# Attention on one core: the last 13 keys as one job per group, three score places, two output banks, one item a turn on each engine

### What does this kernel compute?

```python
def _L0_attn_ref(x, qkv_w, qkv_b, out_w, out_b, rel_pos_emb):   # x: (8, 525, 192), layer-normalised
    scale = HEAD_DIM ** (-0.5)
    qkv = x @ qkv_w.T + qkv_b
    ...
    attn_scores = jnp.einsum('bhtd,bhsd->bhts', q, k)
    rng = jnp.arange(Tx)
    rel_pos = jnp.clip(rng[None, :] - rng[:, None], -MAX_REL, MAX_REL) + MAX_REL   # MAX_REL = 16
    rel_emb = rel_pos_emb[rel_pos]
    rel_scores = jnp.einsum('bhtd,tsd->bhts', q, rel_emb)
    attn = jax.nn.softmax((attn_scores + rel_scores) * scale, axis=-1)
    out = jnp.einsum('bhts,bhsd->bhtd', attn, v)
    out = out.transpose(0, 2, 1, 3).reshape(Bx, Tx, D_MODEL)
    return out @ out_w.T + out_b
```

### What does the change do?

- Scores. A step computes 512 scores into one bank; there are three such places instead of two, and TensorE scores step n + 3 instead of n + 2. The scores of a group's last 13 keys are computed by one new job "K" per group, which VectorE copies to TL and reduces. Queries carry a negative scale, so that the maximum becomes a minimum.
- VectorE. The maximum of a step is a tensor_scalar that takes the minimum with the tail's and accumulates it; it also writes a block of P that the exponential overwrites. The copy of 13 columns per step is gone; a subtraction per group and an exponential of TL per group (ScalarE) come in.
- TensorE. `keep_busy` is gone. O has two banks instead of one, and the transposed blocks have banks of their own.
- Order. Every engine takes one item a turn: TensorE weighs item k - 2, transposes k, scores; ScalarE takes the exponential of step n + 1, then the high part of item k; VectorE takes the low part of item k - 1, then the minimum of step n + 2.
- GpSimd takes from VectorE the third part of queries and keys (`split_d`), the split of the values and the scaling of the layer norms. The stack of the next sequence is loaded part by part, each as soon as its own store has landed.

```diff
--- before
+++ after
...
-    P = sb("P", [128, 3, T], F32)
-    TL = sb("TL", [128, 2, NH2, TAIL], F32)
+    P = sb("P", [128, 3, KT], F32)
+    TL = sb("TL", [128, 4, NH2, TAIL], F32)
+    least_tail = sb("least_tail", [128, 4, NH2], F32)
+    least = sb("least", [128, 4, NH2], F32)
...
-    idle = sb("idle", [128, 128], BF16)
-
-    S = pb("S", [128, 3 * 1024], F32)
-    O = pb("O", [128, 512], F32)
+
+    S = pb("S", [128, 3 * 512], F32)
+    TB = pb("TB", [128, 2 * 512], F32)
     spare = pb("spare", [128, 512], F32)
+    O = pb("O", [128, 2 * 512], F32)
...
-    parts_out = Count(sem("parts_out"), 16 * 3)
+    parts_out = [Count(sem(f"parts_out{s}"), 16) for s in range(3)]
...
+    AT_STEP = {("A", 0): 3, ("A", 1): 4, ("A", 2): 5, ("O", 0): 6, ("O", 1): 7, ("O", 2): 8,
+               ("X", 0): 18, ("X", 1): 19, ("X", 2): 20,
+               ("QK", 0): 22, ("QK", 1): 23, ("QK", 2): 25, ("QK", 3): 26, ("QK", 4): 27, ("QK", 5): 28,
+               ("QK", 6): 29, ("QK", 7): 31,
+               ("D", 0): 32, ("D", 1): 33, ("D", 2): 34, ("D", 3): 35, ("D", 4): 37,
+               ("V", 0): 38, ("V", 1): 39, ("V", 2): 40,
+               ("K", 1): 2, ("K", 2): 9, ("K", 4): 13, ("K", 3): 15, ("K", 5): 16, ("K", 6): 21, ("K", 7): 24,
+               ("K", 8): 30, ("K", 9): 36, ("K", 10): 42, ("K", 0): 48}
...
     def slot(n):
-        return 1024 * (n % 2)
+        return 512 * (n % 3)
 
     def turned_bank(k, rows, cols):
 
-        return S[0:rows, 2048 + 512 * (k % 2):2048 + 512 * (k % 2) + cols]
-
-    def earlier(n, back):
-
-        return n - back
+        return TB[0:rows, 512 * (k % 2):512 * (k % 2) + cols]
...
+    def pe_tail_scores(pe, b, gi, PJ):
+
+        kind, a, i = GROUPS[gi]
+        t0 = 128 * i
+        if gi == 0:
+            pe.wait_ge(stack_in[0].sem, stack_in[0].at(b, 16 * 18 - 1))
+        if gi == NQ:
+            pe.wait_ge(zt_in.sem, zt_in.at(b, 16 * PACK - 1))
+            pe.wait_ge(tail_stack.sem, tail_stack.at(b, PACK - 1))
+        if kind == "T":
+            for x, h in enumerate(range(PACK * a, PACK * (a + 1))):
+                nc.tensor.matmul(PJ[:, 0:TAIL], QZ[:, h, :], QKS[:, KLO, h, KT:T], start=(x == 0), stop=False)
+            return nc.tensor.matmul(PJ[:, 0:TAIL], ident[:, :], Z[:, band_tile(gi), REL:REL + TAIL],
+                                    start=False, stop=True)
+        if i == NQ - 1:
+            band_loaded(pe, b, gi)
+        for h6 in range(NH2):
+            h, out = a * NH2 + h6, PJ[:, h6 * TAIL:(h6 + 1) * TAIL]
+            if i == NQ - 1:
+                nc.tensor.matmul(out, QKS[:, Q, h, t0:t0 + 128], QKS[:, KLO, h, KT:T], start=True, stop=False)
+                last = nc.tensor.matmul(out, ident[:, :], Z[:, band_tile(gi) + h6, 128 + REL:128 + REL + TAIL],
+                                        start=False, stop=True)
+            else:
+                last = nc.tensor.matmul(out, QKS[:, Q, h, t0:t0 + 128], QKS[:, KHI, h, KT:T], start=True, stop=True)
+        return last
...
-        pe.wait_ge(exped.sem, exped.at(b, n - 2 if n >= 2 else n - 1 - n * 1))
+        pe.wait_ge(exped.sem, exped.at(b, n - 3))
...
-        for lo, hi in ((0, min(w1, KT)), (KT, w1)):
-            if lo < hi:
-                for x, (h, q) in enumerate(heads):
-                    nc.tensor.matmul(S[:, base + lo:base + hi], q, QKS[:, KLO, h, lo:hi], start=(x == 0), stop=False)
-                z0 = max(lo, w0)
-                last = nc.tensor.matmul(S[:, base + z0:base + hi], ident[:, :],
-                                        Z[:, tile, z0 - t0 + REL:hi - t0 + REL], start=False, stop=True)
-        for lo, hi in ((w1, KT), (KT, T)):
-            if lo >= w1 and lo < hi:
-                h, q = heads[0]
-                last = nc.tensor.matmul(S[:, base + lo:base + hi], q, QKS[:, KHI, h, lo:hi], start=True, stop=True)
+            heads, tile = [(h, QZ[:, h, :]) for h in range(PACK * a, PACK * (a + 1))], band_tile(gi)
+        w0, w1 = max(0, t0 - REL), min(KT, t0 + 128 + REL)
+        for x, (h, q) in enumerate(heads):
+            nc.tensor.matmul(out[:, 0:w1], q, QKS[:, KLO, h, 0:w1], start=(x == 0), stop=False)
+        last = nc.tensor.matmul(out[:, w0:w1], ident[:, :], Z[:, tile, w0 - t0 + REL:w1 - t0 + REL],
+                                start=False, stop=True)
+        if w1 < KT:
+            h, q = heads[0]
+            last = nc.tensor.matmul(out[:, w1:KT], q, QKS[:, KHI, h, w1:KT], start=True, stop=True)
...
-    def keep_busy(pe, k, times):
-
-        for _ in range(times):
-            nc.tensor.matmul(turned_bank(k, 128, KT).rearrange("p (j t) -> p j t", t=128), idle[:, :], idle[:, :].unsqueeze(1).broadcast_to([128, NK, 128]), start=True, stop=True)
...
-            keep_busy(pe, k, 2)
         if h6 is None:
-            pe.wait_ge(tailed.sem, tailed.at(b, n))
+            pe.wait_ge(tail_exped.sem, tail_exped.at(b, gi))
...
-        s = k % 2
+        s, o0 = k % 2, 512 * (gi % 2)
         if k == 0 or ITEM[k - 1][0] != gi:
-            pe.wait_ge(o_read.sem, o_read.at(b, gi - 1))
+            pe.wait_ge(o_read.sem, o_read.at(b, prior(gi, 2)))
...
+        if kind == "K":
+            t = j % 4
+            eng.wait_ge(turned.sem, turned.at(b, tail_item(prior(j, 4))))
+            if GROUPS[j][0] == "M":
+                nc.vector.tensor_copy(TL[:, t, :, :].rearrange("p h t -> p (h t)"), PJ[:, 0:TROWS])
+                ins = nc.vector.tensor_reduce(least_tail[:, t, :], PJ[:, 0:TROWS].rearrange("p (h t) -> p h t", t=TAIL),
+                                              AX.X, ALU.min)
+            else:
+                nc.vector.tensor_copy(TL[:, t, :, :], PJ[:, 0:TAIL].unsqueeze(1).broadcast_to([128, NH2, TAIL]))
+                ins = nc.vector.tensor_reduce(least_tail[:, t, 0:1], PJ[:, 0:TAIL], AX.X, ALU.min)
...
-                                       bias=bqk[:, oc:oc + 1], scale=SCALE if oc < 2 else 1.0)
+                                       bias=bqk[:, oc:oc + 1], scale=-SCALE if oc < 2 else 1.0)
...
-    def norm_scale(dve, b, which):
+    def norm_scale(pool, b, which):
         src = ht if which == 0 else h2
-        dve.wait_ge(vsummed, norm_no(b, which))
-        dve.wait_ge(rstd_ready, norm_no(b, which))
+        pool.wait_ge(rstd_ready, norm_no(b, which))
+        settle(pool)
         for i in range(NT):
-            ins = nc.vector.tensor_scalar(xn[:, i, :], src[:, i, :], moments[:, i, 0:1], rstd[:, i:i + 1],
+            ins = nc.gpsimd.tensor_scalar(xn[:, i, :], src[:, i, :], moments[:, which, i, 0:1], rstd[:, i:i + 1],
...
-    def split_d(dve, b, s):
-        dve.wait_ge(split3.sem, split3.at(b, s))
-        nc.vector.tensor_tensor(part(s, 2), whole(REST[s]), part(s, 1), ALU.subtract).then_inc(split4.sem, 1)
+    def split_d(pool, b, s):
+        pool.wait_ge(split3.sem, split3.at(b, s))
+        settle(pool)
+        nc.gpsimd.tensor_tensor(part(s, 2), whole(REST[s]), part(s, 1), ALU.subtract).then_inc(split4.sem, 1)
...
     def act_exp(act, b, n):
 
+        gi, h6, k = STEP[n]
         act.wait_ge(maxed.sem, maxed.at(b, n))
-        act.wait_ge(tailed.sem, tailed.at(b, n - 3))
-        k = STEP[n - 3][2] if n >= 3 else STEP[STEPS + n - 3][2] - ITEMS
-        act.wait_ge(turned.sem, turned.at(b, k))
-        nc.scalar.activation(P[:, n % 3, :], S[:, slot(n):slot(n) + T], ACT.Exp, bias=nmax[:, n % 3:n % 3 + 1])\
-          .then_inc(exped.sem, 1)
+        act.wait_ge(turned.sem, turned.at(b, step_item(n - 3)))
+        x = h6 if GROUPS[gi][0] == "M" else 0
+        nc.scalar.activation(P[:, n % 3, :], S[:, slot(n):slot(n) + KT], ACT.Exp,
+                             bias=least[:, gi % 4, x:x + 1], scale=-1.0).then_inc(exped.sem, 1)
+
+    def act_tail_exp(act, b, gi):
+
+        act.wait_ge(tail_shifted.sem, tail_shifted.at(b, gi))
+        t = TL[:, gi % 4, :, :].rearrange("p h t -> p (h t)")
+        nc.scalar.activation(t, t, ACT.Exp).then_inc(tail_exped.sem, 1)
...
+    def split_values(pool, chain, b, half):
 
         v = V[:, :, half * HALF:(half + 1) * HALF].rearrange("p j (h d) -> p j h d", d=HD)
         vs = [VS[:, :, half * NH2:(half + 1) * NH2, 1 + q * HD:1 + (q + 1) * HD] for q in range(3)]
-        if k == 0:
-            if not (isinstance(b, int) and b == 0):
-                dve.wait_ge(weighed.sem, weighed.at(b - 1, ITEMS - 1 if half else TITEM))
-            dve.wait_ge(value_tail.sem, value_tail.at(b, 0))
-            chain(nc.vector.tensor_copy(vs[0], v))
-        elif k == 1:
-            chain(nc.vector.tensor_tensor(v, v, vs[0], ALU.subtract))
-        elif k == 2:
-            chain(nc.vector.tensor_copy(vs[1], v))
-        else:
-            nc.vector.tensor_tensor(vs[2], v, vs[1], ALU.subtract).then_inc(values_split.sem, 1)
+        pool.wait_ge(value_tail.sem, value_tail.at(b, 0))
+        settle(pool)
+        if not (isinstance(b, int) and b == 0):
+            pool.wait_ge(weighed.sem, weighed.at(b - 1, ITEMS - 1 if half else TITEM))
+        settle(pool)
```

(200 more changed lines are left out.)

259 lines of the change are left out of this document (123 added, 136 removed).

### What did one profiled run look like?

One profiled execution on the slowest core, in us unless ns is written; L12 is line 12 of the kernel. 1 busy time (PEld: TensorE's weight loads), 2 busy tenths in 40 slices (PEclk: granted clock), 3 DMA queues, 4 the chain that ended last, 5 costly groups with the idle time before them and its releaser, 6 DMA issues. The chain is left out here.

```text
span 2967.3 us, 48701 instructions
## 1 busy us (share of the span) xinstructions
PE 2226.4 (75%) x17656; PEld 1590.0 (54%) x17656; DVE 2062.5 (70%) x3179; ACT 1510.0 (51%) x2149; POOL 422.9 (14%) x742
## 2 busy tenths in 40 slices
PE   0223476776776778777687785999999999999997
PEld 0122355655555556555565662566666656665665
DVE  5993355645556445564455655699899999999997
ACT  4232244443444433434335446566776777677664
POOL 1324111211212112121122210000000000000000
PEclk9555688888888878979789896999999999999998
DMA  4443715316245152441623502000000000000000
GB/s 122 127 137 94 119 47 104 97 31 116 57 84 109 40 116 57 83 106 30 124 63 70 120 21 114 1 5 13 8 12 4 12 8 12 4 12 8 1 9 13
DMA packets 198408, 171.18 MB, mean 58 GB/s; under 512 B 23093, under 2 KB 194054, under 8 KB 197014
## 3 DMA queue, kind: packets, MB, share of 16 engines
q1 hardware_dynamic: 192097, 163.74, 23.8%
q0 software_dynamic: 4608, 4.66, 0.6%
q10 hardware_dynamic: 1525, 0.31, 0.1%
HBM read 98.26 MB, written 70.36 MB: 57 GB/s over the span
## 5 line engine op out<-in xcount | busy, mean ns | idle before, releaser
L1608 PE MATMUL L<-W2S,E 128*128 128x384 f16 x2112 | 541.4, 334 | 54.9 <-DVE E L1693 39.3
L942 DVE TENSOR_REDUCE nmax<-S 128x1 f32<-128x525 f32 x408 | 286.4, 702 | 388.3 <-PE S L697 303.8
L1610 PE MATMUL L<-W2S,E 128*128 128x192 f16 x2112 | 527.0, 250 | 0.0
L1693 DVE TENSOR_TENSOR E<-E,SP 128x3072 f16<-128x3072 f16 x242 | 434.2, 1798 | 0.0
L912 ACT ACTIVATE PTH<-S 128x512 f16<-128x512 f32 (+1 forms) x496 | 261.8, 536 | 337.5 <-PE S L718 165.8
L919 DVE SCALAR_TENSOR_TENSOR PTL<-S,PTH 128x512 f16<-128x512 f32 (+1 forms) x496 | 295.7, 611 | 157.5 <-ACT PTH L912 153.8
L703 PE MATMUL S<-idle 128*128 128x512 bf16 x816 | 270.5, 416 | 137.9 <-DVE PTL L919 104.0
L718 PE MATMUL S<-ident,P 128*128 128x128 f32 x1632 | 281.8, 300 | 107.2 <-ACT P L900 82.2
L900 ACT ACTIVATE P<-S,nmax 128x525 f32<-128x525 f32 x408 | 282.3, 694 | 154.8 <-DVE nmax L942 153.5
L1587 PE MATMUL L<-E,W1S 128*128 128x384 f16 x1056 | 346.6, 328 | 13.3 <-DVE E L1693 11.7
L1588 PE MATMUL L<-E,W1S 128*128 128x384 f16 x1056 | 346.5, 328 | 0.0
(11 more groups left out here) (246 smaller groups left out, 4013.6 us busy)
## 6 DMA issues: line engine op xcount, KB each, us to landing
skew_dram<-U SPq DMA_DIRECT2D x64, 480.0 KB, 4.7
Z<-skew_dram SPq DMA_DIRECT2D x64, 480.0 KB, 4.2
QKS<-parts_dram SPq DMA_DIRECT2D x288, 98.4 KB, 5.4
parts_dram<-XP SPq DMA_DIRECT2D x24, 590.6 KB, 4.5
ST<-in_L_ffn_w_dram SPq DMA_DIRECT2D x4, 1536.0 KB, 19.4
ST<-in_L_ffn_w_dram SPq DMA_DIRECT2D x2, 3072.0 KB, 17.0
w_dram<-W2S SPq DMA_DIRECT2D x2, 3072.0 KB, 13.9
W2S<-w_dram SPq DMA_DIRECT2D x2, 3072.0 KB, 13.4
```

Source lines behind the costliest of these rows:

```text
L942: nc.vector.tensor_reduce(nmax[:, n % 3:n % 3 + 1], S[:, slot(n):slot(n) + T], AX.X, ALU.max, negate=True)\
L1608: nc.tensor.matmul(L2[:, o:o + 2 * D], E[:, m % 2, 0, k, t], w, start=(m == 0 and k == 0), stop=False)
L1610: last = nc.tensor.matmul(L2[:, o + D:o + 2 * D], E[:, m % 2, 1, k, t], W2S[:, :, m * CP + k, 0, :], start=False, stop=last_k)
L1693: nc.vector.tensor_tensor(out, at, by, ALU.mult).then_inc(basis_ready, 1)
```

### What were the times without the change?

| | us |
|---|---|
| time, median of 3 runs (2945.78 to 2968.45) | 2951.28 |
| time of the profiled execution | 2969.52 |
| its span | 2967.3 |
| busy: TensorE matmul / VectorE / ScalarE / GpSimd | 2226.4 / 2062.5 / 1510.0 / 422.9 |

### What happened to the run time?

Change in run time: -16.0%.

| | before | after |
|---|---|---|
| median, us | 2959.86 (4 runs) | 2486.36 (4 runs, 2481.41 to 2489.08) |
| ratio after to before | | 0.8402 (95% interval 0.8358 to 0.8446) |
| span of the profiled execution, us | 2967.3 | 2486.8 |
| first to last maximum (minimum) of the attention, us | 334.6 to 1763.0 | 331.4 to 1282.4 |
| a step between them (407 intervals), us | 3.51 | 2.34 |

The kernel is 16% faster. The first maximum starts 3 us from where it did; the 477 us between first and last are the whole difference of the spans (480 us). The stages around the attention did not change. The saving is not the same in every sequence. From first maximum to first maximum the six middle sequences take 188.3 us in the mean before and 123.8 after, or 3.69 and 2.43 us a step; the first takes 172.6 and 114.9.

What follows compares the result with a forecast made beforehand. The prediction held that no engine bounds the attention stage, but waits from engine to engine. A step of 2.35 us plus 0.2 for boundaries, 2.55 instead of 3.73 over 408 steps, saves 480 us: 2470 us, range 2360 to 2620.

Steps and rivals of the forecast that it cites:

- the third score place: Attention steps: with three score places the step should come down from 3.73 us to TensorE's work plus coupling, 2.35 us.
- The sum: Whole attention: 2.55 instead of 3.73 us a step, times 408 steps, 480 us less, giving 2470 us.
- TensorE's work: Attention steps: real work without idle matmuls about 332 us of 600, 2.06 us a step at a granted clock near 0.84.
- the coupling: Attention steps: waits between engines on top of TensorE's 2.06 us, put at 0.29 us, making 2.35 us a step.
- the boundaries between sequences: Change of sequence in the attention: 0.2 us a step more, where 20 us held 7 us of TensorE work.
- The loads of the stack: Sequence boundaries: a shorter sequence leaves the stack less time, and earlier loads help only in part; within the 0.2 us a step.
- GpSimd can take this: Attention: GpSimd, busy a fifth of the stage, can take work from VectorE; nine third parts alone free 11 us of 600.
- The idle matmuls: Attention, TensorE: 109 of its 441 busy us in 600 are idle matmuls and not real work.
- The clock: TensorE in the attention: the open point; a denser stream should keep the grant, near 0.84, without idle matmuls.
- The feared other side: Attention: gaps stay, grant falls to 0.5, 3.8 us a step with boundaries, kernel near 2980 us; slower had chance 0.04.
- its bound: VectorE in the attention: from 2.02 us a step, at most 1.9 us remain after tail copies and third parts leave.

### Why was the prediction right, and which of its steps were not?

**The main cause is the turn in which ScalarE reads the jobs between the steps.** A job is a projection or a query term that TensorE makes between two steps and ScalarE reads. The kernel before read it right after TensorE had been asked for it, and took the exponential that TensorE needed next only behind that. ScalarE stood 177 us for query and key jobs alone, and TensorE then stood 82 us for the exponential. With that reading moved one turn later and nothing else changed, the kernel before took 2775.8 us instead of 2957.7: 182 us. With it moved back in the kernel after, that one took 2736.8 us instead of 2486.4: 250 us of the 473. The prediction did not name it. It spoke of each engine using results of the turn before, in general, and rested the slack on the third score place.

**A wait cost twice, by itself and by the clock.** With the reading a turn later in the kernel before, TensorE's wait for the exponential fell from 82 to 1 us; and the same matmuls were busy for 985 us instead of 1074, as the grant in the attention rose from 0.86 to 0.91. The two are 170 of the 197 us by which the attention got shorter in the trace. With the reading moved back in the kernel after, the wait rose from 7 to 97 us and the busy time from 804 to 914 us, at a grant of 0.84 instead of 0.93.

**The other parts, each undone alone in the kernel after:** two score places instead of three cost 92 us; two idle matmuls (their result is overwritten) put back ahead of each transposition 88 us; the stack loaded in one piece behind all its stores 65 us; a copy of 13 columns a step in VectorE's turn 39 us. With the 250 us of the job reading these are 534 us, more than the 473 that the whole change is worth: they overlap, since each was measured with the others in place, and none of them is a share of the gain. Not tried alone: the second output bank, the scores of the last 13 keys as jobs, and the work given to GpSimd.

**The sum hit the number, in part by luck.** The prediction took 3.73 us a step from a stretch of 600 us in the middle and forecast 2.55, 1.18 us less in each of 408 steps: 480 us. Measured are 477 us between first and last maximum. But a step of the six middle sequences went from 3.69 to 2.43 us, 1.26 less, and the last sequence, which has no projections of a next one, was quicker already: it went from 126.0 to 93.5 us, 32.5 us less where the forecast gives it 60. The saving of a middle step was put too low, that of the last sequence too high, and the two cancel: 2470 us forecast, 2486 measured.

**TensorE's work was right, the coupling put too high.** 2.06 us of real work a step were forecast and 2.00 measured from 700 to 1300 us. Waits between the engines were put at 0.29 us a step and the boundaries between sequences at 0.2. In the stretch that holds 252 steps in 600 us the two together are 2.38 less 2.00, 0.38 us.

**The loads of the stack are not what remains.** The prediction held that they would have less time in a shorter sequence and that loading them earlier would help only in part. The matmuls' wait ahead of a sequence's first scores, for a band whose load stands behind those of the stack, fell from 54.6 us in 8 waits to 0.7 in one. With the old order of loads in the kernel after it was 41.0 us in 7. What stays is seen in the waits from 815 to 935 us (us in total, times, longest):

```profile
DVE PTL L993 <- issue: 6.3, 1, 6.3
...
PE O L790 <- issue: 6.2, 1, 6.2
...
ACT P L968 <- issue: 6.0, 1, 6.0
...
PE spare L658 <- POOL xn L921: 5.3, 1, 5.3
```

The first is a stop at the change of sequence, from 816.4 to 822.6 us, in which all three engines stand for nothing that the profile shows, as in the kernel before. The second comes some 40 us later inside the sequence and is new: TensorE stands for the layer norm's scaling, which moved to GpSimd. These rows show it:

```profile
862.82 4.97 POOL L921 TENSOR_SCALAR xn<-ht,moments,rstd 128x192 f32<-128x192 f32 x5 [3.33 <-DMA x_dram<-xn]
...
867.85 1.09 PE L658 MATMUL spare<-ident,xn 128*96 128x128 f32 x4 [5.34 <-POOL xn L921]
```

GpSimd first waits 3.33 us for the store of the scaled rows before, and then needs 4.97 us for five instructions of about 1006 ns, which took 373 to 480 ns each on VectorE. So "GpSimd can take this" was right by its busy time and did not look at its latency: in the attention TensorE's matmuls waited 27.5 us in 6 such waits, against 3.2 in 7 before. What the move to GpSimd gained or lost on the whole was not measured.

**The idle matmuls were counted as work that leaves the path, and in the kernel before they were not on it.** With them alone left out, six executions took 2949.8 to 3013.7 us against 2959.1 of the kernel before: no gain is seen. The ratio, 1.0174, would be a small loss, but the two shortest executions don't show one. In the shortest the granted clock fell from 0.85 to 0.76 in the same stretch, and the other matmuls of the attention took 990 us instead of about 803. Put back into the kernel after they cost 88 us, 0.22 us a step of the 0.6 that a pair lasts. Only once the waits are short does TensorE's own work count.

**The clock held, as forecast.** Without idle matmuls the grant is 0.90 and 0.93 in the two stretches. The feared other side (gaps stay, the grant falls to 0.5, the lower of the clock's two levels, 1.2 and 2.4 GHz) shows only around single stops. It is 0.54 in the 4 us of the wait for GpSimd at 864 us, and the stop costs something behind it too: in the 4 us after that stop TensorE is busy throughout at a grant of 0.60, and four transpositions take 1.06 us there against 0.64 ahead of it. The Trainium skill, "TensorE: Matmul & The Clock Gate", What's actually happening, says that the throttled clock is the default and that activity lifts it. The traces here agree: less matmul work gave a grant of 0.76 in the kernel before, denser work 0.90 and more in the kernel after.

**VectorE was kept within its bound.** At most 1.9 us a step were forecast, 1.77 measured.

### What carries over to other kernels?

Where engines hand work round in turns, read for each wait what stands behind it in the waiting engine's own queue: a small side job that is read in the turn that makes it holds back the result which its maker needs next. Reading it one turn later costs nothing and was worth more here than a third score place, the tail copies taken from VectorE and a better order of loads, each by itself. And before the removal of filler work is counted as a gain, leave it out alone: where TensorE waited, its removal lowered the granted clock and gained nothing, and the filler cost time only once the waits were short. A saving measured in the middle of a loop is not to be multiplied by all its turns when the last turn does less.

### What did the runs show of the hardware that was not expected?

- One subtraction on VectorE (kf, 96x1050 f32, two inputs in SBUF) took 1239 ns in the median in the kernel before and 2464 ns in the kernel after, where it starts while GpSimd runs one of its own. The rows of the kernel after:

```profile
912.96 2.18 POOL L959 TENSOR_TENSOR XP<-kl,XP 96x1050 bf16<-96x1050 f32 x1 [2.04 <-ACT XP L954]
913.78 2.46 DVE L950 TENSOR_TENSOR kf<-kf,XP 96x1050 f32<-96x1050 f32 x1
```

  VectorE ends at 916.24, 1.10 us after GpSimd's end at 915.14, so nearly its own length of before behind it. The Trainium skill, "SBUF — State Buffer", Who interferes with whom, says that a VectorE instruction with two SBUF inputs contends with a GpSimd instruction that reads SBUF, and that this contention is an exclusive lock. These rows agree with it. It happens once a sequence, so it adds some 10 us of VectorE's time at most (8 times 1.2 us, an estimate from the two medians).
- GpSimd needed 2037 ns for a subtraction that took VectorE 1240 ns (2180 ns where one of VectorE's ran beside it), and 1006 ns for a scaling of 128x192 elements that took VectorE 373 to 480 ns.
- At a lower grant the same matmuls are busy for longer: those of the kernel before took 1074 us of the attention at a grant of 0.86 and 985 us at 0.91.
- At most changes of sequence TensorE, VectorE and ScalarE stand still together for about 6 us with no releaser in the trace, in both kernels (VectorE six times before and five times after). No run was made for its cause.
